# The preparation of an attention and expert kernel in another order: first content and off-diagonals, then the first diagonals

## The edit

It reorders the instruction streams of TensorE, ScalarE, VectorE and GpSimd ahead of step 0 and in the first steps. The first head's content scores and turned scores now stand ahead of its diagonals; the first position scores stand behind them, and two of the four blocks made ahead of step 0 now come at steps 0 and 1 (head 8); the blocks of heads 9 and 10 come at steps 2 to 9 in place of 0 to 7. The projection of p for group 2 stands behind that of q, in another PSUM bank. The product for v stands behind the angles, in the bank that held k, and its high half is taken ahead of step 0. The sum and the low half of the first head's turned q are on VectorE in place of GpSimd, and the split of the router's weights stands ahead of step 0.

```diff
--- before.py
+++ after.py
@@ -78,8 +78,8 @@
     W13_AT = {2: 1, 9: 2, 18: 3, 22: 4, 29: 5, 35: 6, 43: 7}
     W2_AT = {5: 0, 13: 1, 20: 2, 26: 3, 32: 4, 38: 5, 45: 6, 53: 7}
 
-    evac_at = {}
-    for d, first in enumerate((0, 4, 12, 20, 27, 34, 42), start=1):
+    evac_at = {0: 2, 1: 3}
+    for d, first in enumerate((2, 6, 12, 20, 27, 34, 42), start=1):
         for t in range(T):
             evac_at[first + t] = T * d + t
 
@@ -174,8 +174,8 @@
         bank = [ctx.enter_context(nc.psum_tensor(f"bank{i}", [P, 512], F32)) for i in range(8)]
         ac_ps, y_ps, bd_ps, tp_ps, x1_ps, x3_ps, pv_ps = bank[0], bank[1], bank[2], bank[3:5], bank[5], bank[6], bank[7]
         turn_ps, heads_ps = (ac_ps, bd_ps, tp_ps[0], tp_ps[1]), (x3_ps, pv_ps, y_ps, x1_ps)
-        x1T_ps, x2T_ps, lg_ps, v_ps = ac_ps, y_ps, y_ps, y_ps
-        p_ps = {2: bd_ps, 3: y_ps}
+        x1T_ps, x2T_ps, lg_ps, v_ps = bd_ps, y_ps, y_ps, pv_ps
+        p_ps = {2: y_ps, 3: y_ps}
         q_ps = (tp_ps[0], y_ps, tp_ps[1], y_ps)
         k_ps = (pv_ps, y_ps, y_ps, y_ps)
 
@@ -203,7 +203,7 @@
                 eng.wait_ge(s[name] if isinstance(name, str) else name, value)
 
         def scores_bank(b):
-            return y_ps if b < T and b % 2 else bd_ps
+            return y_ps if b == 1 else bd_ps
 
         def turned_bank(k):
             return tp_ps[k % 2] if k < UNITS - 3 else (x3_ps, bd_ps, ac_ps)[k - UNITS + 3]
@@ -416,8 +416,6 @@
             add_biases()
             split_wpos()
             split_w13(0)
-            turn_sum(0)
-            turn_low(0)
             pool.wait_ge(s["rows_in"], 16)
             pool.wait_ge(s["norm1"], 1)
             pool.tensor_tensor(acc[:, :, :], acc[:, :, :], bf_bc[:, :].unsqueeze(1).broadcast_to([P, T, D]),
@@ -521,9 +519,8 @@
             act.activation(sd[:, 0, :], mv[:, :, 1], ACT.Sqrt, bias=eps_c[:, 0:1]).then_inc(s["sd_made"], 1)
             four_copies(wq4, wq_sb, "wq4_made")
             act.activation(warm[:, 1:2], eps_c[:, 0:1], ACT.Exp)
+            act.wait_ge(s["x2T_mm"], 1)
             act.wait_ge(s["cols_in"], 32)
-            hold_high(2, "p")
-            act.wait_ge(s["x2T_mm"], 1)
             act.activation(x2T[:, :].rearrange("p (q t) -> p q t", t=T),
                            x2T_ps[:, :].rearrange("p (t q) -> p q t", t=T),
                            ACT.Identity, bias=beta_c, scale=gamma_c).then_inc(s["x2T_made"], 1)
@@ -535,10 +532,14 @@
             hold_high(0, "k")
             hold_high(0, "qu")
             hold_high(2, "qv")
+            hold_high(2, "p")
+            turn_high(0)
             hold_high(2, "qu")
-            turn_high(0)
-            for b in range(T):
-                evac_scores(b)
+            act.wait_ge(s["v_mm"], 1)
+            act.activation(vv[:, :, :, 0:HD], v_ps[:, :].rearrange("p (t h d) -> p t h d", h=H, d=HD),
+                           ACT.Copy).then_inc(s["v_hi"], 1)
+            evac_scores(0)
+            evac_scores(1)
 
             for step in range(0, LAST + 1):
                 for kind, j in pieces.get(step - 1, []):
@@ -546,10 +547,6 @@
                         gate(j)
                 if step in evac_at:
                     evac_scores(evac_at[step])
-                if step == 1:
-                    act.wait_ge(s["v_mm"], 1)
-                    act.activation(vv[:, :, :, 0:HD], v_ps[:, :].rearrange("p (t h d) -> p t h d", h=H, d=HD),
-                                   ACT.Copy).then_inc(s["v_hi"], 1)
                 if step < UNITS:
                     softmax_exp(step)
                 if step - 1 in K_AT:
@@ -600,7 +597,7 @@
                 if t == 0:
                     ge(pe, "slot_p", slots_made("p", n))
                     ge(pe, "slot_qv", slots_made("qv", n))
-                ge(pe, "bd_out", b if b >= T else b - 1)
+                ge(pe, "bd_out", b if b > 2 else b - 1)
                 r = slice(SLOT * g, SLOT * (g + 1))
                 pe.matmul(scores_bank(b)[:, :], slot["qv"][r, n, t * P:(t + 1) * P], slot["p"][r, n - TG, :],
                           start=True, stop=True).then_inc(s["bd_mm"], 1)
@@ -627,10 +624,7 @@
                 mm.then_inc(s["angle_mm"], 1)
 
             def diagonals(p, step=None):
-                if p == 0:
-                    pe.wait_ge(s["edge_set"], 1)
-                    pe.wait_ge(s["enc_in"], 16)
-                else:
+                if p:
                     banks_free(step)
                 ge(pe, "angle_lo", p + 1)
                 for t in range(T):
@@ -648,8 +642,6 @@
                 if t == 0:
                     ge(pe, "slot_k", slots_made("k", n))
                     ge(pe, "slot_qu", slots_made("qu", n))
-                if k == 0:
-                    pe.wait_ge(s["x_lo"], 1)
                 ge(pe, "scored", k)
                 r = slice(SLOT * g, SLOT * (g + 1))
                 mm = pe.matmul(ac_ps[:, :], slot["qu"][r, n, t * P:(t + 1) * P], slot["k"][r, n, :], start=True,
@@ -731,7 +723,6 @@
 
             pe.wait_ge(s["tab_in"], 16)
             pe.wait_ge(s["wp4_made"], 1)
-            project_p(2)
             pe.wait_ge(s["norm2"], 1)
             for t in range(T):
                 mm = pe.transpose(x2T_ps[:, t * P:(t + 1) * P], xn2[:, t, :], idf)
@@ -747,15 +738,22 @@
             project_k(0)
             pe.wait_ge(s["x2Tq_made"], 1)
             project_q(2)
+            pe.wait_ge(s["wp4_made"], 1)
+            project_p(2)
             angles(0)
+            pe.wait_ge(s["slot_k"], 1)
+            for c in range(T):
+                mm = pe.matmul(v_ps[:, c * D:(c + 1) * D], x2T[:, c * P:(c + 1) * P], wv_sb, start=True, stop=True)
+            mm.then_inc(s["v_mm"], 1)
+            content_scores(0)
+            pe.wait_ge(s["edge_set"], 1)
+            pe.wait_ge(s["enc_in"], 16)
+            turned_scores(0)
+            diagonals(0)
+            pe.wait_ge(s["x_lo"], 1)
             position_scores(0)
             position_scores(1)
-            diagonals(0)
-            position_scores(2)
-            position_scores(3)
-            content_scores(0)
             position_scores(evac_at[0])
-            turned_scores(0)
             angles(1, -1)
             for step in range(0, LAST + 1):
                 for k in due(step, LT, UNITS):
@@ -780,13 +778,8 @@
                     angles(ANGLES_AT[step], step)
                 if step - DIAG in ANGLES_AT:
                     diagonals(ANGLES_AT[step - DIAG], step)
-                if step == 0:
-                    pe.wait_ge(s["bd_out"], T)
-                    for c in range(T):
-                        mm = pe.matmul(v_ps[:, c * D:(c + 1) * D], x2T[:, c * P:(c + 1) * P], wv_sb, start=True, stop=True)
-                    mm.then_inc(s["v_mm"], 1)
                 if step == LOGITS_AT:
-                    pe.wait_ge(s["v_lo"], 1)
+                    pe.wait_ge(s["bd_out"], 2)
                     pe.wait_ge(s["wr_lo"], 1)
                     terms = [(a, w) for a in range(2) for w in range(2)]
                     for t in range(T):
@@ -1014,16 +1007,23 @@
             dve.wait_ge(s["cols_in"], 32)
             dve.wait_ge(s["x2T_made"], 1)
             V.tensor_scalar(x2Tq[:, :], x2T_ps[:, :], gamma_c, beta_c, ALU.mult, ALU.add).then_inc(s["x2Tq_made"], 1)
-            make_slot(2, "p")
             dve.wait_ge(s["bias_made"], 3)
             make_slot(0, "qv")
             make_slot(0, "k")
             turn_products(0)
+            dve.wait_ge(s["angle_sin"], 1)
+            V.tensor_tensor(turn_a, turn_a, turn_b, ALU.add).then_inc(s["angle_sum"], 1)
             make_slot(0, "qu")
+            dve.wait_ge(s["angle_hi"], 1)
+            V.tensor_tensor(turned_q[:, 0, 1, 0:S], turn_a, turned_q[:, 0, 0, 0:S], ALU.subtract).then_inc(s["angle_lo"], 1)
+            make_slot(2, "p")
             make_slot(2, "qv")
             make_slot(2, "qu")
             dve.wait_ge(s["x_hi"], 1)
             V.tensor_tensor(xnT[:, 1, :], x1T_ps[:, :], xnT[:, 0, :], ALU.subtract).then_inc(s["x_lo"], 1)
+            V.tensor_copy(wr_hl[:, 0, :], wr_sb).then_inc(s["wr_hi"], 1)
+            dve.wait_ge(s["wr_hi"], 1)
+            V.tensor_tensor(wr_hl[:, 1, :], wr_sb, wr_hl[:, 0, :], ALU.subtract).then_inc(s["wr_lo"], 1)
             place_diagonals(0)
             routing = None
             for step in range(0, LAST + 1):
@@ -1044,9 +1044,6 @@
                     dve.wait_ge(s["v_hi"], 1)
                     V.tensor_tensor(vv[:, :, :, HD:2 * HD], v_ps[:, :].rearrange("p (t h d) -> p t h d", h=H, d=HD),
                                     vv[:, :, :, 0:HD], ALU.subtract).then_inc(s["v_lo"], 1)
-                    V.tensor_copy(wr_hl[:, 0, :], wr_sb).then_inc(s["wr_hi"], 1)
-                    dve.wait_ge(s["wr_hi"], 1)
-                    V.tensor_tensor(wr_hl[:, 1, :], wr_sb, wr_hl[:, 0, :], ALU.subtract).then_inc(s["wr_lo"], 1)
                 if step - 1 in K_AT:
                     make_slot(K_AT[step - 1], "k")
                 if step - 1 in Q_AT:
```

## The computation

```python
xn = layernorm(x)
# attention, on a second layernorm of xn with gamma and beta
q = (xn2 @ Wq + bq); k = (xn2 @ Wk + bk); val = (xn2 @ Wv + bv); p = pe @ Wpos     # 16 heads of 8
AC = einsum('bihd,bjhd->bhij', q + u, k)
BD = _relative_shift(einsum('bihd,jhd->bhij', q + v, p))
attn = softmax((AC + BD) / sqrt(128)); out = (attn @ val) @ Wf + bf
# experts, on xn
logits = xn @ Wr                                     # 8 experts, the best 2 of each row, renormalised
for e in range(8):
    x1, x3 = split(xn @ W13[e]); out = out + cw[:, e:e + 1] * (silu(x1) * x3 @ W2[e])
x = x + attention + experts
```

## The kernel as it stood

| | |
|---|---|
| time, median of 3 runs | 220.08 us (219.58 to 221.24) |
| the profiled execution's own time, and its span | 222.53 us, 220.7 us |
| spans of the 8 cores | 214.1 to 220.7 us |
| busy: TensorE, VectorE, ScalarE, GpSimd | 179.5, 156.4, 140.4, 127.5 us |
| chain that ended last: TensorE, VectorE, issue, GpSimd, ScalarE, DMA | 47%, 18%, 11%, 10%, 9%, 3% |
| first sum of a unit on VectorE (L956) | starts at 29.10 us |

### Profiler output for the unedited kernel

The page is one execution under the profiler, slowest core; times in us unless marked ns, Lnnn a source line. Parts: engine busy times, 40 slices in busy tenths (PEclk is TensorE's granted clock), DMA queues, the critical chain, the costliest instruction groups (busy, mean ns, idle before and its releaser), DMA issues.

```text
span 220.7 us, 4946 instructions; the slowest of 8 cores (214.1 to 220.7 us)
## 1 busy us (share of the span) xinstructions
PE 179.5 (81%) x1716; PEld 121.2 (55%) x1716; DVE 156.4 (71%) x336; ACT 140.4 (64%) x264; POOL 127.5 (58%) x167
## 2 busy tenths in 40 slices
PE   0483886978396995999978888989979999998864
PEld 0140552645146653777647657657567676766653
DVE  0556546688678875587597696876877978769752
ACT  2556336567455787358768676686777874678852
POOL 8435423553228376149798598596986993465210
PEclk9998579999769997699999999999999999999997
DMA  6991063814963039220345352505500550000001
GB/s 136 275 288 32 0 190 107 260 42 168 196 124 160 3 90 199 82 110 3 96 191 193 100 190 88 201 2 193 190 3 0 195 190 4 0 4 0 3 0 48
DMA packets 8175, 24.03 MB, mean 109 GB/s; under 512 B 1176, under 2 KB 4184, under 8 KB 6104
## 3 DMA queue, kind: packets, MB, share of 16 engines
q1 hardware_dynamic: 7864, 23.45, 35.0%
q10 hardware_dynamic: 288, 0.28, 0.6%
HBM read 15.06 MB, written 8.67 MB: 108 GB/s over the span
## 4 chain that ended last, share of the span: by engine, by line
PE 47%; DVE 18%; issue 11%; POOL 10%; ACT 9%; DMA 3%; DVEq 0%; POOLq 0%; ACTq 0%
PE bank L716 8%; PE bank L684 6%; PE bank L669 6%; PE bank L655 5%; PE bank L728 5%; PE bank L638 3%; DVE hb L994 3%; PE bank L641 3%; DVE PTl L963 3%; DMA acc<-x 3%; PE bank L697 3%; ACT hb L507 2%; POOL xn L367 2%; DVE xn L853 2%; PE bank L595 2%
## 5 line engine op out<-in xcount | busy, mean ns | idle before, releaser
L496 ACT ACTIVATE bdr<-bdr,nmax 128x512 f32<-128x512 f32 x64 | 46.2, 722 | 24.6 <-DVE nmax L956 24.2
L963 DVE TENSOR_TENSOR PTl<-bank,PTh 128x512 f16<-128x512 f32 x64 | 43.6, 683 | 3.6 <-ACT PTh L501 3.5
L684 PE MATMUL bank<-tab,bdr 128*128 128x128 f32 x256 | 39.1, 276 | 3.8 <-DVE PTl L963 3.3
L501 ACT ACTIVATE PTh<-bank 128x512 f16<-128x512 f32 x64 | 37.4, 588 | 5.5 <-PE bank L684 5.3
L716 PE MATMUL bank<-xnT,w 128*128 128x512 f16 (+1 forms) x144 | 36.8, 393 | 1.7 <-DVE placed L890 1.3
L684 PEld LDWEIGHTS bank<-tab,bdr 128*128 128x128 f32 x256 | 28.7, 141 | 15.5 <-issue 10.2
L655 PE MATMUL bank<-slot_k,slot_qu 32*128 32x512 f16 x64 | 25.1, 392 | 12.0 <-DVE nmax L956 11.9
L386 POOL TENSOR_SCALAR hh<-hb 128x512 f16<-128x512 f32 (+1 forms) x24 | 14.8, 618 | 27.1 <-DVE hb L1002 26.3
L389 POOL TENSOR_TENSOR hl<-hb,hh 128x512 f16<-128x512 f32 (+1 forms) x24 | 27.8, 1157 | 2.0
L956 DVE CUSTOM_DVE_ANT_0 bdr<-bank,placed 128x512 f32<-128x512 f32 x32 | 22.0, 687 | 8.4 <-PE bank L669 8.1
L994 DVE SCALAR_TENSOR_TENSOR hb<-hb,bank 128x512 f32<-128x512 f32 (+1 forms) x24 | 16.5, 686 | 15.7 <-ACT hb L507 15.7
(11 more groups left out here) (129 smaller groups left out, 342.0 us busy)
## 6 DMA issues: line engine op xcount, KB each, us to landing
scratch<-bdw SPq DMA_DIRECT2D x8, 1026.0 KB, 7.3
bdr<-scratch SPq DMA_DIRECT2D x8, 1024.0 KB, 5.0
wstage<-W SPq DMA_DIRECT2D x8, 344.0 KB
w2stage<-W SPq DMA_DIRECT2D x8, 128.0 KB
trig_sb<-trig SPq DMA_DIRECT2D x1, 640.0 KB, 9.1
enc<-encoded SPq DMA_DIRECT2D x1, 513.0 KB, 11.3
w2stage<-W SPq DMA_DIRECT2D x8, 44.0 KB
tab<-table SPq DMA_DIRECT2D x1, 320.0 KB, 6.9
```

The costliest lines, as they stand in the source:

```text
L496: act.activation(e, e, ACT.Exp, bias=nmax[:, k % GU:k % GU + 1], scale=-1.0).then_inc(s["exp_done"], 1)
L501: act.activation(PTh[:, k % PTR, :], turned_bank(k)[:, :], ACT.Copy).then_inc(s["hi_made"], 1)
L684: mm = pe.transpose(turned_bank(k)[:, c * P:(c + 1) * P], scores_of(k)[:, c * P:(c + 1) * P], idf)
L963: V.tensor_tensor(PTl[:, k % PTR, :], turned_bank(k)[:, :], PTh[:, k % PTR, :], ALU.subtract).then_inc(s["lo_made"], 1)
```

## Timing with the edit

The edit saved 1.0% of the run time.

The changed kernel took 219.33 us (median of 20 runs, 216.26 to 221.97) against 220.83 us for the kernel before in as many runs; the ratio is 0.9897, with a 95% interval of 0.986 to 0.9933. It is 1.0% faster, about 2.3 us. Those medians are 1.5 us apart.

A forecast was written before the change was run, and what follows sets the result against it. Bound by one chain of short steps from engine to engine, no engine full. 2.8 us out of the chain and unit 0 0.9 us earlier give 3.7, minus 0.8 makes 2.9 us: 217.2 us, range 215.6 to 219.8 us.

The forecast's parts named there:

- The main cause: Ahead of unit 2's sum: v product (1.71 us) and router's split (1.06 us) leave the chain, together 2.8 us.
- The forecast that the low part of v stays in front of unit 2's sum: On VectorE, the low part of v keeps its place behind the first gate, so its 0.60 us stays.
- The fear that the clock would stay low for longer: First unit's content delayed, clock near 0.5 longer, two late evacuations in ScalarE's path: 222 us; slower by over 1%: 0.06.
- its 1.06 us: On VectorE, the split of the router's weights stood in the chain ahead of unit 2's sum, 1.06 us.
- Unit 0 was under-sized: Ahead of unit 0: projection costs 0.8 us, sum and low part return 1.1, two position matmuls 0.6; start about 0.9 earlier.
- The give-back in steps 8 and 9: Two more evacuations and score matmuls fall into steps 8 and 9, perhaps 0.8 us lost.
- nothing later hangs on absolute time, so the lead should last: After steps 8 and 9 the lead should last: 3.7 minus 0.8 makes 2.9 us.
- a lead that was under-sized: At unit 2's sum, from 37.75 us to near 34.1 us, a lead of 3.7 us.

## Looking back

### Why the prediction was right, and where it was not

Predicted were 217.2 us from 220.08 us, 2.9 us less; measured are 1.0% less, 2.3 us (the medians of all runs are 1.5 us apart), and the 219.33 us of the changed kernel lie inside the range of 215.6 to 219.8 us.

**The main cause was named.** The v product and the router's split left the chain between the sums of units 0 and 2: 2.77 us by their pieces of the chain. Measured, that stretch fell from 8.95 to 6.53 us. Put back alone, the v product cost 1.3 us there and the router's split 1.4 us; and the two moved alone, in the kernel before, took 6.39 us there and 0.9826 of its time (0.9765 to 0.9887), against 0.9897 for the whole change. So the two moves are enough for the measured gain, and each is needed for the shorter stretch. The whole time doesn't price the parts so finely: with the v product put back it was 0.9928 and with the router's split put back 0.9962, with intervals that overlap the changed kernel's. The sum and low half of the turned q put back on GpSimd cost more than either, 0.9986 (0.9935 to 1.0037), though they left that stretch at 6.56 us.

The forecast that the low part of v stays in front of unit 2's sum held on six of eight cores. On the other two, the slowest among them, TensorE ended later. It was busy 96 to 100% of that stretch, at a granted clock of 0.50 to 0.74, against 80 to 87% at 0.66 to 0.81 in the kernel before. The fear that the clock would stay low for longer came true in this stretch; that this is why 2.4 and not 2.77 us were gained is likely, and no run shows it by itself.

**What made the router's split long was not seen.** The prediction counted its 1.06 us and didn't ask what they were. The operation takes 0.17 us in the changed kernel; in the kernel before all eight cores show 1.06 or 1.07 us, each time beside GpSimd's low half. Core 0 of the kernel before (timeline): both end together.

```profile
35.04 1.09 POOL L371 TENSOR_TENSOR turned_q<-xn,turned_q 128x512 f16<-128x512 f32 x1 [4.42 <-ACT turned_q L491]
35.08 1.07 DVE L1049 TENSOR_TENSOR wr_hl<-wpj,wr_hl 128x8 f16<-128x8 f32 x1
```

The size held because it was what the chain lost, whatever had made it long; put back beside GpSimd the two operations took 1.32 us on every core. It was leaving the chain that paid, and not leaving GpSimd's way: with v and router moved alone the same operation took 1.06 to 1.18 us beside GpSimd on seven of eight cores, in time that VectorE had to spare, and the stretch still fell to 6.39 us.

**Unit 0 was under-sized.** The sum was 0.9 us (0.8 us lost to the projection of p, 1.1 us from sum and low half on VectorE, 0.6 us from two position matmuls); measured are 1.5 us. With sum and low half put back on GpSimd, unit 0 came 1.35 us later, not 1.1 us. The prediction had read the one core on which GpSimd stood idle 1.84 us before the sum; on six of the eight it went to the sum without a pause. On core 0 of the kernel before GpSimd was still splitting the experts' weights (L340) when VectorE's second product ended at 16.64 us, and the sum waited behind it until 18.45 us:

```profile
15.96 0.68 DVE L879 TENSOR_TENSOR xn<-bank,trig_sb 128x512 f32<-128x512 f32 x1
17.01 1.48 POOL L340 TENSOR_TENSOR w<-wstage,w 128x688 f16<-128x688 f32 x1
18.45 1.26 POOL L367 TENSOR_TENSOR xn<-xn 128x512 f32<-128x512 f32 x1
```

And fewer score blocks ahead of unit 0 are worth more than two matmuls in the old order: with v and router moved, they brought unit 0 from 17.86 to 15.71 us. There TensorE's fifth block stands in front of the turned scores and waits for ScalarE's evacuations (0.57 us on the slowest core of the kernel before). In the new order the blocks stand behind unit 0's scores: with all four put back, unit 0 stayed at 15.76 us and the stretch from unit 0 to 2 grew to 8.10 us. The start of unit 0 differs by 1 us and more between the cores of one execution, so these two figures carry half a microsecond of doubt.

**The give-back in steps 8 and 9 held in kind**, 0.5 us for the forecast 0.8 us, and only in step 9 (4.5 to 5.0 us). With the score blocks' old schedule put back it vanished (8.65 to 8.18 us).

**The step that failed was "nothing later hangs on absolute time, so the lead should last".** Between units 10 and 18 the changed kernel lost 1.1 us (mean of eight cores, in an execution that was the longest of its runs) to TensorE's clock. Step 17, in which TensorE is busy from end to end, takes 3.97 us at a granted clock of 1.00 and 5.37 us at 0.71; it or step 11 was lengthened on 6 of 8 cores, against 2 of 8 in the kernel before. The changed kernel with the router's split, the sum and low half, or the old score blocks put back shows it too, on 8, 7 and 6 cores, in executions that are not the longest of theirs. With sum and low half back on GpSimd this loss was larger: a lead of 3.0 us at unit 8 shrank to 0.3 us, and the kernel took 0.9986. So the earlier unit 0 (1.5 us) was used up by step 9 and by the clock, and what is left at the end is about the 2.4 us between units 0 and 2. That the forecast came out near is in part luck: a lead that was under-sized (3.7 us at unit 2, where the traces have 3.9 us, and 4.4 us at unit 8) met a give-back that was under-sized too (0.8 us, where the traces have 1.8 us by unit 63).

How much is used up depends on which core is asked. The mean span of the eight cores fell from 216.7 to 213.5 us, by 3.2 us, and with any one of the four parts put back (v product, router's split, sum and low half, old score blocks) it was 215.5 to 216.2 us. But the slowest core, which sets the time, stood 2.9 us above the mean, and 1.6 us with v and router moved alone (mean span 214.2 us, four runs). So the rest of the change may still help a typical core.

What decides whether steps 11 and 17 fall into a low clock stays open. It isn't the late blocks alone (5 of 8 cores with them in the old order, 6 of 8 without them in the new one), nor how far behind the normalisation unit 8 comes: 46.2 us with v and router moved alone had 1 such core, 46.35 us with the router's split put back had 8. One profiled execution of each kernel doesn't tell more.

### What to carry to other kernels

Ask of a short operation that takes long what ran beside it, and whether anything waits for it: here a 128x8 operation of 0.17 us took 1.07 us, and moving it out of the chain was worth over 1 us even where it stayed as long. Take out of the chain what has a gap elsewhere (an independent product behind a wait), and test each part alone: two parts gave a gain no smaller than the whole change's here, and on the slowest core the rest was used up later. A lead is counted where it ends, not where it arises: compare steps of all cores with the granted clock beside them.

### What the runs showed of the hardware

**VectorE and GpSimd hold each other up.** The 128x512 sum took 0.69 us on three cores of the changed kernel and up to 1.69 us on another; on core 0 the low half took 0.98 us beside GpSimd's addition, which itself took 1.72 us in place of 1.26 us:

```profile
17.83 1.72 POOL L421 TENSOR_TENSOR acc<-acc,bf_bc 128x512 f32<-128x512 f32 x1
...
19.12 0.98 DVE L1018 TENSOR_TENSOR turned_q<-xn,turned_q 128x512 f16<-128x512 f32 x1
```

The profile counts such waiting as busy. In the kernel before, in the changed kernel with the router's split put back, and in the kernel before with v and router moved, on eight cores each, the operation of the split that GpSimd held up ended 0.01 to 0.03 us after GpSimd's every time. The Trainium skill (SBUF — State Buffer, "SBUF: two separate sides") says that the two share a pair of ports under an exclusive lock, held for a whole instruction, when VectorE reads two SBUF inputs or runs in a two-port mode. By that rule the router's split, which reads two SBUF inputs, could not end before GpSimd's operation did, and the trace agrees: on core 0 of the kernel before it ended at 36.15 us and GpSimd's at 36.13 us.

**The same step at two clocks, on cores of one execution.** With the router's split put back, step 17 took 5.45 to 5.47 us on all eight cores; in the changed kernel it took 3.97 us on three cores and 5.33 to 6.16 us on five. Before it TensorE was busy 72% of step 15 and 60% of step 16 on core 0; on core 4, which kept its clock, 72% and 58%. The work of TensorE just ahead of the step doesn't tell the cores apart. The Trainium skill (TensorE: Matmul & The Clock Gate, "What's actually happening") says that the window in which the chip looks at TensorE's activity runs freely and isn't reset when a kernel starts. By that rule the same work can meet either clock, depending on when it starts, and the spread over cores agrees with it; no run here shows the window itself.
